# Head weight products moved into the quantizing stage of a six-stage transformer kernel

### What is the reference?

```python
def _L0_ffn_ref(x, w_gate, w_up, w_down, up_reorder_index, down_reorder_index):
    qx, sx, sc = _reorder_quantize_x(xf, up_reorder_index)       # per-token maxima, fp8
    g = _qlinear(qx, sx, sc, w_gate, up_reorder_index, out_idx=down_reorder_index)
    u = _qlinear(qx, sx, sc, w_up, up_reorder_index, out_idx=down_reorder_index)
    t = silu(g) * u
    qt, st, sct = _reorder_quantize_x(t, down_reorder_index)
    return _qlinear(qt, st, sct, w_down, down_reorder_index)     # weights: per-row maxima, fp8

def _L1_xattn_ref(hidden_q, kv_c, Wq, w_kc_q, w_kc_kv, W_qr, W_kr, Wo):   # 16 heads
    q_hk = (hidden_q @ Wq.T).reshape(b, s, H, K)
    q_big = einsum('bshk,hkq->bshq', q_hk, w_kc_q)
    kv_rope = kv_c * cos + rotate_half(kv_c) * sin
    q_r = einsum('bshq,hqr->bhsr', q_big, W_qr)
    k_r = einsum('bld,hdr->bhlr', kv_rope, W_kr)
    attn = softmax(einsum('bhsr,bhlr->bhsl', q_r, k_r))
    ctx_c = einsum('bhsl,bld->bhsd', attn, kv_rope)
    ctx_lat = einsum('bhsd,hkd->bshk', ctx_c, w_kc_kv)
    return ctx_lat.reshape(b, s, H * K) @ Wo.T

x = x + _L0_xattn_ref(ctx, ctx, mask, pad, layernorm(x), Wq, bq, Wk, bk)  # softmax(qk * x_norm + mask)
x = x + _L0_ffn_ref(layernorm(x), ...)
x = x + _L1_xattn_ref(layernorm(x), ctx, ...)
x = x + _L1_ffn_ref(layernorm(x), ...)                                    # routed experts
```

### What does the change do?

The sums of the tokens' rows come out of the attention's update, and 11 of the 16 sums of squares are taken there by ScalarE; ScalarE also takes over the normalizing there, and the loops are written out. In the quantizing stage the maxima of the weights are taken in three parts, the first before the chunks and the others among them. The products of the 16 heads stand between the chunks, one head at about every 2.4 chunks, with weights loaded into single buffers; both results are stored in DRAM. The preparing stage keeps the token tiles, keys and values, and loads `out_w` from DRAM; latent attention waits for those loads before their use.

```diff
+                pool.wait_ge(rstd_done, b + 1)
+                pool.tensor_tensor(shift[:, tiles], neg_mean[:, tiles], rstd[:, tiles], ALU.mult).then_inc(shifts, 1)
...
+            def token_means(b):
+                tiles = slice(TPB * b, TPB * (b + 1))
+                pool.wait_ge(x_done, TPB * (b + 1))
+                pool.tensor_scalar(tok["neg_mean"][:, tiles], tok["sum"][:, tiles], -1.0 / D, 0.0, ALU.mult, ALU.add).then_inc(tok_means, 1)
...
+                if n % TPB == 2:
+                    token_means(n // TPB - 1)
+            token_means(B - 1)
...
+            def normalize(n):
+                act.wait_ge(shifts, n // TPB + 1)
+                after(act, z_scaled, n - 1)
+                act.activation(xn[:, n % 2, :], x_res[:, n, :], ACT.Identity, bias=shift[:, n:n + 1], scale=rstd[:, n:n + 1]).then_inc(xn_done, 1)
+            def square(n):
+                act.wait_ge(tok_means, n // TPB + 1)
+                after(act, tok_squares, n)
+                act.activation(unread[:], x_res[:, n, :], ACT.Square, bias=tok["neg_mean"][:, n:n + 1], accum_out=tok["sq"][:, n:n + 1]).then_inc(tok_squares, 1)
+            normalize(0)
+            for n in range(NT):
+                if n + 1 < NT:
+                    normalize(n + 1)
+                exps(n, n % TPB)
+                if n % TPB == TPB - 2 and n + 2 < NT:
+                    keep_queries(n // TPB + 1)
+                if n >= SQUARE_LAG:
+                    square(n - SQUARE_LAG)
+            act.wait_ge(tok_squares, NT - SQUARE_LAG)
...
-                dve.scalar_tensor_tensor(tile_or(x_res, n), prob[:, s, :], rinv[:, s:s + 1], tile_or(x_res, n),
-                                         ALU.mult, ALU.add).then_inc(x_done, 1)
+                dve.scalar_tensor_tensor(x_res[:, n, :], prob[:, s, :], rinv[:, s:s + 1], x_res[:, n, :],
+                                         ALU.mult, ALU.add, accum_out=tok["sum"][:, n:n + 1]).then_inc(x_done, 1)
...
-                after(dve, z_scaled, n - 1)
-                dve.tensor_scalar(xn[:, s, :], tile_or(x_res, n), column(mean, n), column(rstd, n),
-                                  ALU.subtract, ALU.mult).then_inc(xn_done, 1)
...
+SQUARE_LAG = 5
...
+        mid_weights = sb("w_midweights", [P, MID_WIDTH])
+        out_weights = sb("w_outweights", [P, HEAD_WIDTH - MID_WIDTH])
+        mid = sb("w_mid", [P, R])
+        a_parts = sb("w_aparts", [P, 2, KC, 2, R], F32R)
+        b_parts = sb("w_bparts", [P, 2, D], F32R)
+        ps_m = ps("w_psm", [P, 512])
+        ps_a = ps("w_psa", [P, KC, 2, R])
+        ps_b = ps("w_psb", [P, D])
...
-        SQUARES = (0, 6, 11, 16, 16)
+        TOPS = ((0, 6), (6, 14), (14, N))
+        TOPS_AT = {4: 1, 11: 2}
+        def head_at(o):
+            k = (o - 1) * H // (ALL - 4)
+            return k if 0 <= k < H and (o < 2 or (o - 2) * H // (ALL - 4) < k) else None
...
+            def load_mid(k):
+                sp.dma_start(mid_weights[:], d["head_weights"][k // 2][:, (k % 2) * HEAD_WIDTH:(k % 2) * HEAD_WIDTH + MID_WIDTH]).then_inc(mid_loaded, 16)
+            def load_out(k):
+                sp.dma_start(out_weights[:], d["head_weights"][k // 2][:, (k % 2) * HEAD_WIDTH + MID_WIDTH:(k % 2 + 1) * HEAD_WIDTH]).then_inc(out_loaded, 16)
+            load_mid(0)
+            load_out(0)
+            for k in range(H):
+                if k + 1 < H:
+                    sp.wait_ge(b_mm, k + 1)
+                    load_out(k + 1)
+                    sp.wait_ge(a_mm, k + 1)
+                    load_mid(k + 1)
+                sp.wait_ge(b_lo, k + 1)
+                sp.dma_start(scr["b"][k], b_parts[:].rearrange("p a n -> p (a n)").bitcast(F32)).then_inc(b_stored, 16)
+                if k % 2:
+                    sp.wait_ge(a_lo, k // 2 + 1)
+                    sp.dma_start(scr["a"][k // 2], a_parts[:].rearrange("p a c h r -> p (a c h r)").bitcast(F32)).then_inc(a_stored, 16)
...
+                    act.wait_ge(scales, 3 + 3 * sum(c >= first for first, _ in TOPS[1:]))
...
-            for n in range(NT):
-                if n:
-                    act.wait_ge(summed, n)
-                act.activation(unread[:], x_res[:, n, :], ACT.Copy, accum_out=tok_sum[:, n:n + 1]).then_inc(summed, 1)
-            act.wait_ge(means, 2)
...
+            def keep_mid(k):
+                act.wait_ge(mid_mm, k + 1)
+                after(act, a_mm, k)
+                act.activation(mid[:], ps_m[:, :R], ACT.Copy).then_inc(mid_done, 1)
+            def keep_out(k):
+                act.wait_ge(b_mm, k + 1)
+                after(act, b_stored, 16 * k)
+                act.activation(b_parts[:, 0, :], ps_b[:], ACT.Copy).then_inc(b_hi, 1)
+            def keep_queries(i):
+                act.wait_ge(a_mm, 2 * i + 2)
+                after(act, a_stored, 16 * i)
+                act.activation(a_parts[:, 0], ps_a[:], ACT.Copy).then_inc(a_hi, 1)
+            def heads(o):
+                if (k := head_at(o)) is not None:
+                    keep_mid(k)
+                if (k := head_at(o - 1)) is not None:
+                    keep_out(k)
+                if (k := head_at(o - 2)) is not None and k % 2:
+                    keep_queries(k // 2)
...
+            for n in range(NT - SQUARE_LAG, NT):
+                square(n)
...
-                    if kind is DOWN and c < KC:
-                        for n in range(SQUARES[c], SQUARES[c + 1]):
-                            square(n)
+                    if has(kind, c):
+                        heads(kind["seen"] + c)
...
+            def head_mid(k):
+                pe.wait_ge(mid_loaded, 16 * (k + 1))
+                after(pe, mid_done, k)
+                for c in range(QC):
+                    ins = pe.matmul(ps_m[:, :R], mid_weights[:, c * P:(c + 1) * P], mid_weights[:, QC * P + c * R:QC * P + (c + 1) * R], start=(c == 0), stop=(c == QC - 1))
+                ins.then_inc(mid_mm, 1)
+            def head_out(k):
+                pe.wait_ge(out_loaded, 16 * (k + 1))
+                after(pe, b_lo, k)
+                pe.matmul(ps_b[:], out_weights[:, :DC], out_weights[:, DC:], start=True, stop=True).then_inc(b_mm, 1)
+            def head_queries(k):
+                pe.wait_ge(mid_done, k + 1)
+                if k % 2 == 0:
+                    after(pe, a_lo, k // 2)
+                for c in range(KC):
+                    ins = pe.matmul(ps_a[:, c, k % 2, :], mid_weights[:, QC * (P + R) + c * P:QC * (P + R) + (c + 1) * P], mid[:], start=True, stop=True)
+                ins.then_inc(a_mm, 1)
+            def heads(o):
+                if (k := head_at(o)) is not None:
+                    head_mid(k)
+                    head_out(k)
+                if (k := head_at(o - 1)) is not None:
+                    head_queries(k)
...
+                    heads(kind["seen"] + c)
...
+            def weight_tops(g):
+                first, last = TOPS[g]
+                dve.tensor_reduce(top[:, first:last], raw[:, first:last, :], AX_X, ALU.max, apply_absolute_value=True).then_inc(maxima, 1)
+                make_scales(slice(first, last), g)
+            def down_tops():
+                dve.wait_ge(down_loaded, 16)
+                dve.tensor_reduce(top[:, N:], raw_d[:], AX_X, ALU.max, apply_absolute_value=True).then_inc(maxima, 1)
+                make_scales(slice(N, N + KC), 3)
+            def token_tops(h):
+                tiles = slice(h * NT // 2, (h + 1) * NT // 2)
+                dve.wait_ge(centred, (h + 1) * NT // 2)
+                dve.tensor_reduce(tok_top[:, tiles], raw[:, tiles, :], AX_X, ALU.max, apply_absolute_value=True).then_inc(tok_maxima, 1)
...
+            def keep_out_rest(k):
+                dve.wait_ge(b_hi, k + 1)
+                dve.tensor_tensor(b_parts[:, 1, :], ps_b[:], b_parts[:, 0, :].bitcast(F32), ALU.subtract).then_inc(b_lo, 1)
+            def keep_queries_rest(i):
+                dve.wait_ge(a_hi, i + 1)
+                dve.tensor_tensor(a_parts[:, 1], ps_a[:], a_parts[:, 0].bitcast(F32), ALU.subtract).then_inc(a_lo, 1)
+            def heads(o):
+                if (k := head_at(o - 2)) is not None:
+                    keep_out_rest(k)
+                if (k := head_at(o - 3)) is not None and k % 2:
+                    keep_queries_rest(k // 2)
...
-            dve.tensor_reduce(top[:, :N], raw[:], AX_X, ALU.max, apply_absolute_value=True).then_inc(maxima, 1)
...
+            weight_tops(0)
...
+                    if kind is WEIGHTS and c in TOPS_AT:
+                        weight_tops(TOPS_AT[c])
+                    if kind is WEIGHTS and c == NT:
+                        token_tops(0)
+                    if kind is WEIGHTS and c == N - 3:
+                        down_tops()
...
+            for n in range(NT):
+                sp.wait_ge(x_lo, n + 1)
+                sp.dma_start(xT_dram[n // TPB][n % TPB].rearrange("p c a n -> p (c a) n"),
+                             xT[:, n % 4].rearrange("p c a n -> p (c a) n").bitcast(F32)).then_inc(xT_stored[n % 4], 16)
```

(113 more changed lines are left out.)

246 lines of the change are left out of this document (66 added, 180 removed).

### What did one profiled run look like?

How to read it: one execution, slowest core, us unless ns; L and a number is a source line. 1 busy time by engine, 2 the same in 40 slices (tenths; PEclk the granted TensorE clock), 3 DMA queues, 4 the chain that set the end, 5 groups by cost and what they waited for, 6 DMA issues and landing times. The chain is left out here.

```text
span 1391.3 us, 18962 instructions
## 1 busy us (share of the span) xinstructions
PE 1119.1 (80%) x5573; PEld 838.3 (60%) x5573; DVE 996.7 (72%) x1899; ACT 692.5 (50%) x1374; POOL 450.0 (32%) x403
## 2 busy tenths in 40 slices
PE   3422227988667648999999999999999999949998
PEld 1101113444255536788888888888888888737886
DVE  5999965999764427777777777777777777628885
ACT  2247694666423326655565655656555565402221
POOL 3817003454360004333333333334333333300000
PEclk8555557999867759999999999999999999978999
DMA  7401003000069882334334343342433422042101
GB/s 261 131 27 50 0 1 148 0 31 31 31 208 358 268 268 72 96 80 144 92 103 126 77 144 81 106 136 64 141 96 99 137 60 57 1 163 75 38 30 46
DMA packets 70907, 141.79 MB, mean 102 GB/s; under 512 B 8237, under 2 KB 36679, under 8 KB 69575
## 3 DMA queue, kind: packets, MB, share of 16 engines
q1 hardware_dynamic: 67943, 131.20, 30.9%
q0 software_dynamic: 2912, 9.96, 2.2%
HBM read 77.16 MB, written 30.42 MB: 77 GB/s over the span
## 5 line engine op out<-in xcount | busy, mean ns | idle before, releaser
L1251 POOL TENSOR_TENSOR l_prob<-l_prob,l_rinv 128x512 f32<-128x512 f32 x256 | 266.3, 1040 | 497.7 <-DVE l_rinv L1414 497.7
L1373 ACT ACTIVATE l_pT<-l_psp 128x512 fp32r<-128x512 f32 x256 | 153.0, 597 | 239.7 <-PE l_psp L1293 239.6
L1306 PE MATMUL l_psc<-l_pT,l_kv 128*128 128x512 f32 x768 | 240.9, 422 | 0.0
L1422 DVE TENSOR_REDUCE l_nmax<-l_pss 128x1 f32<-128x512 f32 x256 | 174.9, 683 | 63.1 <-PE l_pss L1286 60.4
L1426 DVE TENSOR_TENSOR l_pT<-l_psp,l_pT 128x512 fp32r<-128x512 f32 x256 | 176.7, 690 | 57.5 <-ACT l_pT L1373 56.7
L1321 PE MATMUL l_pso<-out_w,l_cT 128*128 (+1 forms) x768 | 208.9, 396 | 3.1 <-DVE l_acc L1439 3.1
L1378 ACT ACTIVATE l_prob<-l_pss,l_nmax 128x512 f32<-128x512 f32 x256 | 175.4, 685 | 46.1 <-DVE l_nmax L1422 41.0
L1321 PEld LDWEIGHTS l_pso<-out_w,l_cT 128*128 128x128 f32 x768 | 144.0, 188 | 38.7 <-DVE l_acc L1439 4.9
L1293 PE MATMUL l_psp<-ident,l_prob 128*128 128x128 f32 x1024 | 156.2, 275 | 10.4 <-POOL l_prob L1251 10.2
L1286 PE MATMUL l_pss<-l_kst,l_qst 128*128 128x512 f32 x512 | 161.4, 397 | 2.3 <-ACT l_prob L1378 1.2
L1293 PEld LDWEIGHTS l_psp<-ident,l_prob 128*128 128x128 f32 x1024 | 124.3, 140 | 55.8 <-POOL l_prob L1251 27.7
(11 more groups left out here) (197 smaller groups left out, 1827.9 us busy)
## 6 DMA issues: line engine op xcount, KB each, us to landing
l_kst<-l_kpair SPq DMA_DIRECT2D x128, 256.0 KB, 4.4
l_aw<-s_a SPq DMA_DIRECT2D x32, 512.0 KB, 3.2
p_w<-in_head_weights SPq DMA_DIRECT2D x8, 1728.0 KB, 11.2
s_xT<-p_xT SPq DMA_DIRECT2D x16, 512.0 KB, 9.6
l_xT<-s_xT SPq DMA_DIRECT2D x16, 512.0 KB, 7.4
x_res<-in_x SPq DMA_DIRECT2D x4, 1024.0 KB, 12.3
s_x<-x_res SPq DMA_DIRECT2D x4, 1024.0 KB, 4.3
s_a<-p_a SPq DMA_DIRECT2D x8, 512.0 KB, 9.5
```

The source lines that it names most:

```text
L1251: pool.tensor_tensor(prob[:, j % 4, :], prob[:, j % 4, :], rinv[:, j % 4:j % 4 + 1].broadcast_to([P, S]), ALU.mult).then_inc(normed, 1)
L1306: ins = pe.matmul(ps_c[:, slot, :], kv[:, x, c, :], pT[:, slot, y, c, :], start=(c == 0 and m == 0), stop=(c == TPB - 1 and m == 2))
L1373: act.activation(pT[:, (at // 4) % 2, 0, :, (at % 4) * P:(at % 4 + 1) * P], ps_p[:, at % 2, :].rearrange("p (c n) -> p c n", n=P), ACT.Cop ...
L1422: dve.tensor_reduce(nmax[:, j % 4:j % 4 + 1], ps_s[:, j % 2, :], AX_X, ALU.max, negate=True).then_inc(max_done, 1)
```

### What were the times without the change?

| stage | stretch | PE | DVE | ACT | POOL | clock | DMA share |
|---|---|---|---|---|---|---|---|
| masked attention (0 to about 91) | 35 to 70 | 16.22 | 33.55 | 7.66 | 30.68 | 0.60 | 0.46 |
| quantizing, weights | 105 to 140 | 9.85 | 32.81 | 27.56 | 25.43 | 0.50 | 0.14 |
| quantizing, tokens | 140 to 175 | 9.76 | 31.87 | 23.11 | 0.00 | 0.50 | 0.00 |
| quantizing, down weights (to about 216) | 175 to 210 | 7.94 | 21.59 | 31.26 | 0.00 | 0.50 | 0.00 |
| gated block (to about 386) | 245 to 280 | 31.83 | 33.99 | 22.20 | 15.16 | 0.98 | 0.00 |
| preparing the heads (387 to about 493) | 440 to 475 | 24.29 | 12.38 | 10.58 | 1.06 | 0.69 | 0.98 |

### What did the forecast say?

Stages don't overlap, so each was taken to end on its own limit. Attention 7 us and preparing 44 gained, latent 2 and quantizing 30 lost: 19 us gained, near 1380 us, 1352 to 1404 in 8 cases of 10.

### What happened to the run time?

The changed kernel takes 1439.07 us (median of 4 runs, 1434.42 to 1445.04) against 1399.2 us before: the ratio is 1.03, with an interval of 1.0257 to 1.0342. It is 40 us slower where 19 us of gain were forecast.

What follows compares the result with a forecast made beforehand.

Steps and rivals of the forecast that it cites:

- 8 us ahead of the heads: Quantizing stage: time before the first head's round, added to sixteen rounds and the end; 8 us.
- 135 us for sixteen rounds: Quantizing stage: each head's load, three products and one chunk's turning take 8.2 us or a little more, about 135 us.
- 12 us behind them: Quantizing stage: time from the end of the sixteen heads' rounds to the end of the stage; 12 us.
- 155 us: Whole quantizing stage with the heads in it, against 125 us before: 30 us lost.
- 7 us in the attention: Attention: 9.1 us of normalizing leave VectorE, but GpSimd will not follow all of that; 7 us gained.
- the 42 counted: Preparing stage: 44 us gained as heads' products, copies and weight loads go, less 2 us the latent stage may give back.
- 3.2 us for a load: Quantizing stage, head's round: load into single buffers, taken like a 512 KB one, 3.2 us; waits for previous head's last product.
- 4.3 for the products: Quantizing stage, head's round: TensorE's three products, 3.6 us before, estimated at 4.3 us at the half clock granted there.
- 0.7 for a chunk's turning: Quantizing stage, head's round: one chunk's turning between the head's products takes 0.7 us.
- The 22 us released: Quantizing stage: early start on a part of the maxima and the moved squares release some 11 us each.
- taken for 63 us: Preparing stage without heads: normalizing, turning and splitting of 16 tiles behind statistics, some 21 MB moved; 63 us for 107.
- The other side: Quantizing stage: loads slow as 9.6 us stores, half clock; round 12 us, stage past 210, kernel about 1438; slower 0.14.

### Why was the prediction wrong?

**The main cause.** The kernel is 40 us slower because the sixteen head products, put between the chunks of the quantizing stage, lengthen it by 81.4 us (201.4 us with them, 120.0 us in a run with the heads back in the preparing stage and the rest of the change kept), while the preparing stage wins only 37.6 us by their leaving (115.7 us in that run, 78.1 us in the changed kernel). That run took 1394.94 us, level with the kernel before, so the rest of the change neither cost nor won anything that the times resolve. Of the 81.4 us, 36.7 us come from the single buffers of the head weights: with two buffers for them and nothing else changed the stage took 164.7 us. TensorE then no longer stood 47.8 us at the loads, and its products became 14.9 us shorter at a higher granted clock. The rest, 44.7 us, is what the heads cost with their loads hidden.

**The step that failed.** The forecast put the quantizing stage at 8 us ahead of the heads, 135 us for sixteen rounds and 12 us behind them, 155 us, 30 us more than before. It took 201.4 us, 78.6 us more than before. The terms that were too small are the round of a head (sixteen of the measured 10.8 us are 173 us, not 135) and the end of the stage (20 us behind the last round, not 12); the 8 us ahead were 8.5. The other gains missed about 15 us more: 7 us in the attention that did not come, and 34.2 us in the preparing stage for the 42 counted. Together that is the way from 19 us won to 44.2 us lost in the span.

**How the trace shows the loads.** The chain of waits of the changed kernel between 101 and 264 us, from the first to the last head:

```profile
ACT w_mid L533 <- PE w_psm L580: 79.2, 15, 6.6
PEld w_psm L580 <- DMA w_midweights<-in_head_weights: 50.7, 12, 6.0
PE w_psm L580 <- DMA w_midweights<-in_head_weights: 47.8, 12, 5.8
POOL w_raw L501 <- ACT w_v L518: 38.9, 11, 7.5
DVE w_v L670 <- ACT w_v L518: 36.6, 17, 6.3
```

TensorE waits for a load in 12 of the 16 rounds, ScalarE for TensorE's product, VectorE and GpSimd for ScalarE's next scaled chunk: one wait, handed on from engine to engine. The largest entry, ScalarE's, was not the one to remove. When ScalarE was made to copy mid a chunk later, this wait fell by 32.1 us over the stage, its wait for the second product rose by 22.9 us, and the kernel still took 1437.63 us. When the load was hidden, the kernel took 1405.51 us.

**The round of a head: right mechanism, too small a size.** The prediction had said that single buffers put the load on the round, 3.2 us for a load, 4.3 for the products and 0.7 for a chunk's turning, 8.2 us or a little more, about 135 us for sixteen. Sixteen heads began between 101.07 and 262.90 us, 10.8 us apart. In one round, read from the trace between 236.42 and 246.65 us, the load took 4.71 us instead of 3.2 and the products 5.1 instead of 4.3. The 3.2 us were the median of a 512 KB load in the latent stage. Here a 544 KB load has a median of 4.6 us. The two that had no store issued within 8 us behind them landed in 3.8 us; the other fourteen, with a store of 512 KB 0.4 to 0.8 us behind, took 4.1 to 5.9 us. That the stores are the reason is not shown: with two buffers for the weights, loads that had no store within 4 us behind them took 4.0 to 5.6 us, with other head loads on their way. The 4.3 us were too few by the rows of before: 3.6 us per head had been measured in the preparing stage at a granted clock of 0.69, and taken by the clock alone to the 0.50 of the quantizing stage they are 5.0 us, by estimate.

**The end of the stage: not priced.** 12 us were allowed behind the heads; from the start of the last head to the end it was 31.1 us, where a round and those 12 would be 20. The four chunks of the down weights all come behind the last head, through two slots: VectorE and ScalarE wait for each other by turns. From their first scaling to the end of the stage it is 28.9 us in the changed kernel (265.08 to 294.0 us), and as long in the run with the heads back (183.83 to 212.7 us).

**The 22 us released: 2.8 us.** The prediction counted 11 us for the earlier start on a part of the maxima and 11 us for the squares. They are not a term of its sum; they stand in it only as the short 8 us ahead of the heads and 12 behind. With the heads back and all the rest of the change kept, the stage took 120.0 us for the 122.8 of before. Busy time in the kernel before, of the stage and of its last part, from the first scaling of the down weights to the last copy of their turned chunks:

```profile
92.00:216.00 124.00, 28.67 (x197) 17.57 (x197) 99.97 (x121) 94.88 (x172) 29.30 (x22) 0.50 0.04 14
...
183.10:212.20 29.10, 5.31 (x45) 4.45 (x44) 14.96 (x14) 26.40 (x45) 0.00 (x0) 0.50 0.00 1
```

and in the run with the heads back:

```profile
92.00:213.00 121.00, 28.70 (x197) 17.55 (x197) 100.12 (x130) 75.02 (x118) 23.95 (x22) 0.50 0.04 15
...
183.80:209.60 25.80, 5.51 (x45) 4.37 (x44) 14.95 (x14) 13.91 (x13) 0.00 (x0) 0.50 0.00 1
```

VectorE has 100 us to do in both: the maxima were moved, not taken away. The first scaling came 15 us earlier in the stage (96.8 us for 111.5), but the down weights began no earlier (183.8 us for 183.1): the head start was paid back among the chunks. All sixteen squares stood in the last part before; eleven went to the attention and five to the stage's start. ScalarE's busy time in that part fell from 26.40 to 13.91 us, and the part became only 3.3 us shorter. The prediction had taken ScalarE for the engine that this part ends on, because it was busy 31 of 35 us there; that most of its work could leave for so little shows that it was not.

**The attention: 7 us forecast, nothing gained.** The quantizing stage starts at 92.6 us for 92.5. The 9.1 us of normalizing left VectorE, but GpSimd's own list had no room: in the kernel before, its addition and two gathers for a tile, with their gaps, already filled 3.9 us of a tile's 3.94. One tile of the kernel before:

```profile
48.93 0.69 DVE L287 TENSOR_TENSOR a_z<-a_z,a_bothb 128x512 f32<-128x512 f32 x1
...
49.82 1.28 POOL L181 TENSOR_TENSOR a_bothb<-a_maskb,a_padb 128x512 f32<-128x512 f32 x1
...
50.44 1.22 DVE L272 SCALAR_TENSOR_TENSOR x_res<-a_prob,a_rinv,x_res 128x512 f32 x1
```

and one of the changed kernel:

```profile
47.48 2.03 DVE L316 TENSOR_TENSOR a_z<-a_z,a_bothb 128x512 f32<-128x512 f32 x1
47.68 1.27 POOL L200 TENSOR_TENSOR a_bothb<-a_maskb,a_padb 128x512 f32<-128x512 f32 x1
49.10 1.24 POOL L204 DMA_INDIRECT w_raw<-in_L_ffn_w_gate,w_idx  x1 [0.16 <-issue]
...
50.33 0.75 DVE L304 SCALAR_TENSOR_TENSOR x_res<-a_prob,a_rinv,x_res 128x512 f32<-128x512 f32 x1
50.65 1.26 POOL L204 DMA_INDIRECT w_raw<-in_L_ffn_w_gate,w_idx  x1 [0.30 <-issue]
```

GpSimd's addition used to meet VectorE's update of `x_res`; now it meets the sum of scores and bias (`a_z`). That sum took 691 ns in all 16 tiles before; now its median is 2027 ns, and it spans GpSimd's whole 1.27 us addition. The 14.4 us more of it (25.5 us for 11.1) eat the 9.1 us of normalizing that left and the 5.5 us by which the update became shorter (17.5 to 12.0 us). A tile beside GpSimd's work went from 3.94 to 4.25 us, of which GpSimd's three instructions and their gaps are 4.2; the last tiles, with GpSimd done, went from 3.49 to 2.91 us. The Trainium skill, page "SBUF — State Buffer", section "SBUF: two separate sides", says that VectorE, with two SBUF inputs, and a GpSimd instruction that reads SBUF take a shared pair of ports by an exclusive lock for a whole instruction. The trace agrees as far as it goes: 0.69 us alone and 1.27 us of GpSimd's sum make about the 2.03 us seen. No run changed the attention alone, so that these two pace it is read from the trace and not tested.

**The preparing stage: 42 us forecast with what the latent stage gives back, 34.2 us measured.** The heads' work left as said. What remained was taken for 63 us, but the DMA engines were full for most of it. In the changed kernel, busy time by stretch, and TensorE's wait for the latent stage's first load (us in total, times, longest):

```profile
464.00:480.00 16.00, 3.94 (x16) 3.13 (x16) 13.49 (x34) 2.80 (x5) 13.86 (x15) 0.55 0.51 142
480.00:536.00 56.00, 16.96 (x64) 11.86 (x64) 25.62 (x48) 12.06 (x20) 7.03 (x7) 0.50 1.07 380
...
PE l_psqk L1324 <- DMA l_krw<-s_kr: 26.2, 1, 26.2
```

380 GB/s for 56 us are 21.3 MB, about the 21 MB that were counted for the whole stage, and TensorE is busy 17 of 56 us. They move at the end of the stage, not spread over it: in the 16 us before, 142 GB/s make 2.3 MB. TensorE's wait at the end was 13.8 us before the change. That the transfers set the length is read from these rows; reading the products back later was not tried.

**The other side.** The strongest way to a slower kernel was put at a round of 12 us, a stage past 210 us and 1438 us. Its place was right, and at 10.8 us and 201.4 us it came near that time. Its reason, loads as slow as stores of 9.6 us, was not: they took 4.6 us. By its own terms, 9.6 us with 4.3 and 0.7, the round would have been 14.6 us and not 12. So that 1438 us met the measured 1439.07 is luck: it was the losses above, in the round, the end of the stage and the gains that did not come, that added up.

**What stays open.** With the loads hidden, the heads still cost 44.7 us in the stage. A second buffer for the result took away ScalarE's 19.8 us wait for a store and shortened the stage by 3.7 us, but in that run the weights of the second product had a single buffer again, and TensorE waited 12.6 us for them; two buffers for all of these at once were not run. The copy of mid moved as well took 26.7 us off ScalarE's wait for the first product, put 12.0 us on its wait for the second, and gave 5.3 us. Cutting VectorE's subtractions of the low parts to 32 columns (the rest stays zero) took away 11.6 us of its work in the stretch with the heads and gave 3.3 us. So none of these steps gave back much of the 44.7 us, and VectorE's work alone is not the limit. What is left seems spread over the handing to and fro between ScalarE, VectorE and TensorE, each in its fixed order, and the one single buffer; which of it would have to go first is not settled. With two buffers for the weights of the first and third product and for the result, and the copy of mid later, the kernel stood level with the one before (1398.17 us, ratio 0.9995, 0.9971 to 1.0019), so the idea was not bound to lose 40 us, but it did not win in any form tried here.

### What carries over to other kernels?

Before work is put into the gaps of another stage, trace one round of it through its buffers. Here a load into a single buffer stood on the round (4.71 of 10.23 us in one of them), and it stopped the host pipeline too: ScalarE stood 6.11 us at a copy with the next chunk's scaling behind it in its list. Don't price such a load, or the products, from a stage with other transfers and another granted clock: here they took 4.6 us for 3.2 and 5.1 us for 4.3. Moving work earlier or to another engine won little here, where the busy engine kept the same sum of work and where two engines waited for each other by turns; look at the length of the stretch, not at the busiest engine in it. And ask what the engine beside it will run into: 9.1 us taken off VectorE were lost again beside GpSimd.

### What did the runs show of the hardware?

- A VectorE addition of two SBUF tiles of 128x512 took 691 ns with no GpSimd addition under way (all 16 in the kernel before, 5 of 16 in the changed one), and had a median of 2027 ns in the changed kernel, where most met GpSimd's own two-input addition. The profile shows this as a longer instruction, not as idle time.
- TensorE's granted clock averaged 0.54 of full speed between 101 and 264 us of the changed kernel, near the lower of its two levels (1.2 GHz); TensorE was busy 91.74 of 163 us there and stood 47.8 us at the loads. With the loads hidden it averaged 0.65 between 101 and 228 us, with TensorE busy 76.85 of 127 us, and the 128x512 head product's mean fell from 1114 to 959 ns.
